# The order of an expert's first matrix and of the maxima's scores on TensorE

### What does this kernel compute?

```python
attn = softmax(einsum('bhqd,bhkd->bhqk', q, k) * scale)      # b=4, h=16, T=1024
out  = einsum('bhqk,bhkd->bhqd', attn, v)

g, m = top_k(probs, 256)                                     # 4 x 8 experts, 256 tokens each
xin  = x[m]
h    = gelu(einsum('nekd,edf->nekf', xin, w1))               # 128 -> 512, the first matrix
h    = einsum('nekf,efd->nekd', h, w2)                       # 512 -> 128
```

### What was edited?

In a step with a first matrix the four pieces are issued one after another, and the tiles of the maxima that lay after the second piece and after the fourth are all issued behind the fourth. The table that says how many maxima have been handled at each slot now counts the whole duration of the four pieces at slot 8, where it counted half of it at slot 9 and half at slot 11.

```diff
@@ feed_table
-            if slot in (9, 11) and piece == UP:
-                clock += 2 * FOUR
+            if slot == 8 and piece == UP:
+                clock += 4 * FOUR
@@ TensorE's loop over the steps
                     sum_values(r - 1)
                 feed(s, 7)
                 if piece == UP:
-                    for q2 in range(2):
-                        up(u, 2 * q2)
-                        up(u, 2 * q2 + 1)
-                        feed(s, 9 + 2 * q2)
+                    for q in range(4):
+                        up(u, q)
                 if piece == DOWN:
                     for j in range(4):
                         down(u, j, s)
                         feed(s, 8 + j)
...
                 feed(s, SLOTS - 1)
```

### Where does the old version spend its time?

How to read it: one execution, slowest core, us unless ns; L and a number is a source line. 1 busy time by engine, 2 the same in 40 slices (tenths; PEclk the granted TensorE clock), 3 DMA queues, 4 the chain that set the end, 5 groups by cost and what they waited for, 6 DMA issues and landing times.

```text
span 1695.4 us, 21156 instructions
## 1 busy us (share of the span) xinstructions
PE 1399.1 (83%) x7736; PEld 581.4 (34%) x7736; DVE 1349.3 (80%) x2170; ACT 1001.8 (59%) x1253; POOL 697.6 (41%) x425
## 2 busy tenths in 40 slices
PE   4778978967967885778888898998999998999866
PEld 2544544434434453222223233323333232333211
DVE  7599899899989997988887777878877878787711
ACT  5256755775685640036576656665666667566686
POOL 0399389868449612014112246131256222221220
PEclk9699999989989985569899999999999999999978
DMA  8354455245134324002102104111214121210120
GB/s 273 114 170 143 148 177 177 68 164 169 68 113 174 112 66 124 2 20 86 46 9 45 33 7 120 27 27 31 45 14 119 33 46 13 45 33 11 17 72 17
DMA packets 76291, 134.71 MB, mean 79 GB/s; under 512 B 10806, under 2 KB 44598, under 8 KB 76086
## 3 DMA queue, kind: packets, MB, share of 16 engines
q1 hardware_dynamic: 61596, 116.57, 21.8%
q0 software_dynamic: 14592, 16.79, 5.5%
HBM read 107.51 MB, written 32.11 MB: 82 GB/s over the span
## 4 chain that ended last, share of the span: by engine, by line
PE 41%; DVE 29%; issue 13%; ACT 12%; POOL 3%; DMA 1%; SPq 0%; DVEq 0%; POOLq 0%; ACTq 0%
DVE top L1485 12%; PE ps L2010 10%; PE ps L1988 7%; ACT big L991 6%; DVE h_ring L1149 6%; PE ps L1998 4%; PE ps L2059 4%; PE ps L2069 3%; DVE hc_ring L1156 3%; POOL h_ring L506 2%; PE ps L1837 2%; DVE places L1465 2%; PE ps L1723 1%; PE ps L1662 1%; PE ps L1714 1%
## 5 line engine op out<-in xcount | busy, mean ns | idle before, releaser
L1485 DVE TENSOR_REDUCE top<-ps 128x1 f32<-128x512 f32 x1024 | 646.4, 683 | 188.8 <-PE ps L1988 185.4
L991 ACT ACTIVATE big<-ps 128x1024 f32<-128x1024 f32 x512 | 493.7, 1027 | 313.7 <-PE ps L1998 312.0
L506 POOL TENSOR_TENSOR h_ring<-dtx,b_ring 128x1024 f32<-128x1024 f32 x128 | 305.3, 2404 | 175.6 <-DVE y L1248 79.3
L1988 PE MATMUL ps<-k_op,q_op 48*128 48x512 bf16 x1024 | 279.3, 413 | 73.6 <-DVE top L1485 68.0
L1149 DVE TENSOR_TENSOR_SCAN h_ring<-ps,h_ring 128x1024 f32<-128x1024 f32 x128 | 289.6, 2279 | 15.6 <-POOL h_ring L506 10.7
L2010 PE MATMUL ps<-big,v_grp 128*32 128x512 f32 x2048 | 289.6, 639 | 4.7 <-ACT o_T L999 4.0
L643 POOL DMA_INDIRECT acc_dram<-y_out,row x64 | 100.7, 1573 | 422.0 <-DVE y_out L1531 382.1
L1998 PE MATMUL ps<-q_op,k_op 51*128 51x512 bf16 x1024 | 206.6, 403 | 53.7 <-ACT big L991 38.6
L1988 PEld LDWEIGHTS ps<-k_op,q_op 48*128 48x128 bf16 x1024 | 66.3, 94 | 389.5 <-DVE top L1485 318.4
L714 ACT ACTIVATE ps<-dt_,a_neg 128x1024 f32<-128x1024 f32 x128 | 143.0, 1127 | 86.7 <-DVE h_ring L1149 84.2
L1723 PE MATMUL ps<-hc_ring,ident 128*128 128x512 f32 x384 | 182.9, 601 | 0.0
(11 more groups left out here) (232 smaller groups left out, 1615.3 us busy)
## 6 DMA issues: line engine op xcount, KB each, us to landing
b_ring<-b_dram SPq DMA_DIRECT2D x128, 512.0 KB, 3.9
q_op<-ops_dram SPq DMA_DIRECT2D x32, 192.0 KB, 3.6
k_op<-ops_dram SPq DMA_DIRECT2D x32, 192.0 KB, 4.6
ops_dram<-qk_parts SPq DMA_DIRECT2D x7, 768.0 KB, 3.5
w<-in_w POOLq DMA_DIRECT2D x16, 256.0 KB, 3.7
ops_dram<-qk_parts SPq DMA_DIRECT2D x7, 512.0 KB, 4.5
x_all<-in_x SPq DMA_DIRECT2D x4, 512.0 KB, 6.4
xn_all<-slots_dram SPq DMA_DIRECT2D x4, 512.0 KB, 6.1
```

What stands on the lines that cost most here:

```text
L506: nc.gpsimd.tensor_tensor(h_sb[i], dtx[:, h], b_sb[i], ALU.mult).then_inc(S("bx_ready"), 1)
L991: A(big[r % 2][:, 2 * pair:2 * pair + 2].rearrange("p j c -> p (j c)"), banks(bank, 2), ACT.Exp, scale=HD ** -0.5).then_inc(S("exp_done"), 1)
L1485: V.tensor_reduce(top2[:, c, h * NBLK + k:h * NBLK + k + 1], b_, AX_X, ALU.max).then_inc(S("top_done"), 1)
L1988: M(bank("top_done", n + 1), q_op[r, o, k * P:(k + 1) * P], k_op[r, o, cols[c]], start=True, stop=True).then_inc(S("s_ps"), 1)
```

### How long did it take before?

| | before |
|---|---|
| time, median of 3 runs (lowest to highest) | 1698.05 us (1697.68 to 1699.03) |
| the profiled execution: time, span | 1697.25 us, 1695.4 us |
| TensorE busy | 1399.1 us (83%) |
| VectorE busy | 1349.3 us (80%) |
| ScalarE busy | 1001.8 us (59%) |
| GpSimd busy | 697.6 us (41%) |
| first matrix (L2059) on TensorE, first and last start | 872.4 and 1570.8 us |
| VectorE's row maxima (L1485) | 1024 of 683 ns, 646.4 us |

### What was expected?

TensorE was taken to set the pace where the change acts, standing only for banks not yet free. Losses of 1.2 and 0.4 us, half of each, about 0.8 us times 16, gave some 12 us more: 1710 us, range 1698 to 1720.

### What happened to the run time?

The edit cost 0.59% of the run time.

| | before | after |
|---|---|---|
| time, median of 7 runs (lowest to highest) | 1698.0 us (1697.4 to 1699.03) | 1704.51 us (1703.59 to 1716.37) |
| ratio, 95% interval | | 1.0059 [1.0038, 1.0079] |
| the profiled execution: time, span | 1697.25, 1695.4 us | 1713.03, 1711.2 us |
| mean granted clock of the profiled execution | 0.917 | 0.904 |

The kernel is slower, and its executions spread more. Four of seven took 1703.6 to 1704.5 us at a mean granted clock of 0.909; three took 1712.0 to 1716.4 us at 0.901 to 0.905. The profile is of one of the latter and so shows more of the cause than the median execution has. (The ratio is near that of the means, 1708.2 and 1698.1 us; the medians alone would give 1.0038.) The profiled execution was 2.0 us behind before the first unit began; that lies in the first layer, where no instruction moved.

A forecast was written before the change was run, and what follows sets the result against it.

The forecast's parts named there:

- VectorE runs dry for some 2 us more, then six tiles come together and the fourth, fifth and sixth each wait: Behind four pieces in a row: fourth tile starts 1.17 us after the first, fifth and sixth each wait 0.62 us.
- The next scores come after 6.4 us in place of 5.55: From a unit's first piece to the next scores: 3.8 + 1.2 + 1.2 + 0.2 = 6.4 us, against 5.55 us before.
- A unit with four tiles, then two, loses 1.2 us: Unit with four tiles after its first pair of pieces, two after its second: VectorE's later finish costs 1.2 us.
- the way to the other side: Earlier activations, not VectorE, set what follows: eight units gaining 1.0 us would end at 1690 us; chance of faster 0.13.
- A unit with two tiles, then four, loses 0.4 us: Unit with two tiles first, four after: ScalarE's waits of 0.21 and 0.53 us absorb part of the delay, leaving 0.4 us.
- Half of each kind, times 16, some 12 us from VectorE's queue: Over all 16 units, half of each kind: about 0.8 us per unit, some 12 us longer in total.
- a queue term: Delay from VectorE emptying the maxima's tiles one by one through three banks, counted at some 12 us over 16 units.

### Why the time came out in the forecast range, and the reason did not hold

The main cause of the slower kernel is TensorE's clock. The score tiles that now stand together behind the four pieces keep TensorE waiting for the banks that VectorE empties, 0.57, 0.21 and 0.21 us in front of the fourth, fifth and sixth, and behind that row the granted clock falls from 2.4 to 1.2 GHz for some 3.4 or 6.8 us in seven of the 16 units of the profile after, which is of one of the longer executions; in the profile before this happens in none. Matmuls that did not change then take nearly double: eight of the values' product 1.93 us in place of 1.06.

What shows it is work put into those waits, as extra score tiles whose results nothing uses, at the same pace of VectorE's tiles. With two of them in each gap and four in the longest, none of the seven falls is left. One unit's stretch, up to the next unit, went from 43.69 us with 6.8 us of low clock to 40.89 us with none, below the 41.40 us of before. The six stretches that are free of falls both before and with these extra tiles took 256.16 us before, 261.84 us in the changed order, and 256.82 us with the extra tiles. Extra tiles of full width, fewer of them, brought the changed order on one chip from 1711.1 to 1704.9 us; the same number at an eighth of the width did not (1713.1 us), so it is the work in the gaps that counts. In all 77 executions on record whose clock is known, of seven kernels in either order, the time goes with the mean granted clock (correlation -0.97), and no kernel's mean lies more than 1.4 us off one straight line through them; that alone does not say what lowers the clock.

The whole time came back only in part: with the most extra tiles the median was 1703.7 us against 1698.0 us for the kernel before, from 1693.6 us at a mean clock of 0.918 to 1708.7 us at 0.907. Falls at other places stayed or moved in, and why is not shown.

The Trainium skill, in "TensorE: Matmul & The Clock Gate", section "A second HAM failure mode: psum-queue depth-cycling", tells of a kernel where short idles between groups of matmuls, while they cycle through banks, make the clock swing. This case's trace agrees, with 71.7 us at 1.2 GHz between the first and the last unit after the change and 37.5 us before.

The prediction, point by point:

- *VectorE runs dry for some 2 us more, then six tiles come together and the fourth, fifth and sixth each wait.* Right: in the fourth unit its idle time ahead of the tiles was 3.64 us where it had been 1.92 us, and the tiles came as forecast, the fourth 1.17 us after the first and then one every 0.60 us.
- *The next scores come after 6.4 us in place of 5.55.* Oversized: 6.00 us in the fourth unit, as the pieces took 3.63 us and not 3.8, and the scores start with the sixth tile. VectorE ends its six reductions 7.74 us after the first piece, where it was 7.04: 0.7 us later and not 1.2.
- *A unit with four tiles, then two, loses 1.2 us.* This step failed, and in its sign. ScalarE's second activation of the pieces and with it the exponentials start earlier, by 1.13 us in the fourth unit, and that is what TensorE waits for next (0.28 us where it waited 0.63 us). With the clock held by the extra tiles two such units gained 0.5 us each (42.49 to 41.99, 41.40 to 40.89). It is the way to the other side that the prediction named, earlier activations that set what follows, and gave too little weight.
- *A unit with two tiles, then four, loses 0.4 us.* Right in sign, undersized: 0.7 to 0.8 us with the clock held (47.56 to 48.24, 42.65 to 43.48).
- *Half of each kind, times 16, some 12 us from VectorE's queue.* The time fell in the range (1704.51 us; timed a second time, 1711.09 us), but for another reason, and so in part by luck: a queue term that was far too large stood in for a clock term that was missing. At an equal time at low clock the changed order is 2.0 us longer, and that is about what is left for the queue. Nor do the terms give quite that sum: half of 1.2 and half of 0.4 us times 16 is 12.8 us, and the units are not half of each kind: seven have four tiles and then two, six two and then four, two have two and two, one four and four. The prediction had no term for the clock, although the profile of before showed that it falls at times in this layer.

Open: why the changed order took 1704 us in four executions and 1712 to 1716 us in three. The clock goes with it (0.909 against 0.901 to 0.905), but where the falls lie in the shorter ones was not seen.

### What carries over to other kernels?

When work is moved on an engine whose clock can fall, ask not only how long it will wait but whether the waits will now stand close together: three waits of 0.2 to 0.6 us in one place, 1.0 us together, cost one unit here 2.8 us (43.69 against 40.89 us with the waits filled), because the matmuls behind them ran at half speed. Compare the duration of instructions that the change didn't touch, and lay two traces side by side from mark to mark; a mean clock over 740 us (0.97 against 0.95) hides a fall that one stretch of 14 us shows as 0.76. And where two engines are delayed and one is hastened, follow which of them the next wait is for before adding up.

### What was not expected of the hardware?

An extra tile that uses the other 64 rows of the array ran fully beside the tile in front of it: both started at 1395.82 and took 0.39 us, so one tile in a gap filled nothing, and two did. And 3.4 us at 1.2 GHz lengthened the stretch of one unit by 1.3 us (43.48 to 44.81) and that of another by 1.5 us (40.89 to 42.42), close to half of the 3.4 us, 1.7 us, which is an estimate of the work that TensorE loses at half the clock. Over the whole stretch of 16 units it cost less: 17.1 us more at the low clock went with 4.2 us.
